# Expert results of three passes stored in slot order and gathered back by token tile

**Trace summary.** One profiled execution on the slowest core, in us unless ns is written; L12 is line 12 of the kernel. 1 busy time (PEld: TensorE's weight loads), 2 busy tenths in 40 slices (PEclk: granted clock), 3 DMA queues, 4 the chain that ended last, 5 costly groups with the idle time before them and its releaser, 6 DMA issues.

```text
span 431.0 us, 9447 instructions
## 1 busy us (share of the span) xinstructions
PE 296.2 (69%) x2552; PEld 241.5 (56%) x2552; DVE 284.4 (66%) x1397; ACT 217.7 (51%) x617; POOL 193.0 (45%) x209
## 2 busy tenths in 40 slices
PE   0723988993977768950485378089997668988840
PEld 0722977982952457720234262058877667977730
DVE  4676683371846996889899988998539683326220
ACT  1741766461877956412650445036645855765620
POOL 2005677777670067532000000067774217778772
PEclk9999999896975999995598558569999979998995
DMA  6941125225110012130000030012124303255310
GB/s 214 419 143 28 48 52 148 53 46 148 43 53 12 3 44 50 40 110 1 0 1 0 2 97 1 0 39 56 54 52 137 105 10 108 75 170 151 73 42 0
DMA packets 27904, 30.46 MB, mean 71 GB/s; under 512 B 4414, under 2 KB 23104, under 8 KB 27600
## 3 DMA queue, kind: packets, MB, share of 16 engines
q1 hardware_dynamic: 21600, 16.74, 12.0%
q0 software_dynamic: 6256, 13.12, 11.7%
HBM read 17.98 MB, written 12.32 MB: 70 GB/s over the span
## 4 chain that ended last, share of the span: by engine, by line
PE 35%; DVE 31%; ACT 9%; issue 9%; POOL 8%; DMA 6%; DVEq 1%; ACTq 0%; POOLq 0%; SPq 0%
PE y_ps L603 12%; DVE state L1215 6%; DVE step_pf L1211 5%; PE h_ps L589 4%; POOL y_rows L446 3%; PE h_ps L591 3%; PE h_ps L590 3%; PE h_ps L523 3%; DMA xs<-x_rows,from_row 3%; DMA step_pf<-last_rows,from_row 3%; ACT xn L705 2%; PE shared L651 2%; POOL out L440 2%; DVE stats L880 2%; DVE x L1124 2%
## 5 line engine op out<-in xcount | busy, mean ns | idle before, releaser
L758 ACT ACTIVATE hT<-h_ps,b 128x128 f32<-128x128 f32 x368 | 104.9, 368 | 54.3 <-PE h_ps L591 53.0
L430 POOL DMA_INDIRECT xs<-x_rows,from_row x69 | 67.6, 980 | 137.6 <-DVE from_row L1053 117.2
L603 PE MATMUL y_ps<-w,hT 128*128 x736 | 108.2, 292 | 8.7 <-DVE xs L1115 4.2
L603 PEld LDWEIGHTS y_ps<-w,hT 128*128 128x128 f32 x736 | 93.3, 199 | 14.2 <-issue 11.5
L446 POOL DMA_INDIRECT y_rows<-xs,to_row x69 | 69.8, 1011 | 62.6 <-DVE xs L1115 44.2
L589 PE MATMUL h_ps<-xT,w 128*128 128x128 f16 x368 | 74.4, 229 | 8.1 <-ACT xT L748 7.0
L591 PE MATMUL h_ps<-xT,w 128*128 128x128 f16 x368 | 74.3, 229 | 0.0
L590 PE MATMUL h_ps<-xT,w 128*128 128x128 f16 x368 | 73.8, 228 | 0.0
L748 ACT ACTIVATE xT<-xT_ps 128x256 f16<-128x256 f16 x92 | 35.7, 391 | 39.4 <-PE xT_ps L576 39.0
L505 PE MATMUL shared<-ident,xn 128*128 128x128 f32 x96 | 22.2, 379 | 46.1 <-ACT xn L705 46.1
L1215 DVE TENSOR_REDUCE state<-step_pf 128x16 f32<-128x48 f32 x256 | 51.1, 199 | 3.8
(11 more groups left out here) (122 smaller groups left out, 462.7 us busy)
## 6 DMA issues: line engine op xcount, KB each, us to landing
x_rows<-xhl SPq DMA_DIRECT2D x12, 256.0 KB, 3.1
xhl<-y_rows SPq DMA_DIRECT2D x12, 256.0 KB, 3.4
x<-x_in SPq DMA_DIRECT2D x8, 256.0 KB, 7.7
step_pf<-w_in SPq DMA_DIRECT2D x1, 2048.0 KB, 10.1
w<-w_in SPq DMA_DIRECT2D x1, 2048.0 KB, 15.4
xs<-x_rows,from_row POOLq DMA_INDIRECT x69, 3.4
y_rows<-xs,to_row POOLq DMA_INDIRECT x69, 2.3
last_rows<-x SPq DMA_DIRECT2D x4, 256.0 KB, 2.9
```

Source lines behind the costliest of these rows:

```text
L430: pool.indirect_dma_start(out=to[:, i, :], out_offset=None, in_=rows, in_offset=bass.IndirectOffsetOnAxis(ap=from_row[p][:, i:i + 1], axis ...
L603: ins = pe.matmul(y_ps[i % 2][:, 0:D], hT[i % 2][:, c * P:(c + 1) * P], flat[:, bass.ds(e * F + c * D, D)], start=(c == 0), stop=(c == FC ...
L758: act.activation(hT[i % 2][:, c * P:(c + 1) * P], h_ps[i % 2][:, c * P:(c + 1) * P], ACT.Gelu, bias=b1[:, bass.ds(e * FC + c, 1)], scale=1 ...
```

**Old kernel.**

| what | before |
|---|---|
| median of 3 runs | 431.28 us (431.11 to 434.15) |
| span of the profiled execution | 431.0 us |
| TensorE busy | 296.2 us (69%) |
| VectorE busy | 284.4 us (66%) |
| ScalarE busy | 217.7 us (51%) |
| GpSimd busy | 193.0 us (45%) |
| fetches of passes 0 to 2 (L430), x69 | 67.6 us, 980 ns each |
| scatters of passes 0 to 2 (L446), x69 | 69.8 us, 1011 ns each |

**Computes.**

```python
def _L0_ffn_ref(x, W1, b1, W2, b2, Wr, br):
    logits = x @ Wr + br
    idx = jnp.argmax(logits, axis=-1)
    gates = take_along_axis(softmax(logits), idx)
    for ei in range(8):
        h = gelu(xf @ W1[ei] + b1[ei])
        y = h @ W2[ei] + b2[ei]
        out = out + y * (gf * (idxf == ei))[:, None]

def step(x, inp):                      # 256 steps, one after the other
    z_new = d_t * (S_t * z - DT * A_t * S_t * y)
    y_new = d_t * (DT * S_t * z + S_t * y)
    x_new = concatenate([z_new, y_new]) + F_t

x = x + 0.5 * ffn(layernorm(x))
x = x + attn(layernorm(x))             # projections, the scan, output product
x = x + 0.5 * ffn(layernorm(x))
```

**Change tried.** The scatters of passes 0 to 2 and the loads of token rows go. SyncE stores the results of a pass in slot order, as plain transfers of up to four tiles. When a pass is stored in full, GpSimd issues 16 indirect DMAs, one for each block of 128 tokens, that gather its results into token order (`to_tokens`). The fetches of a pass's tiles are no longer woven with scatters: GpSimd issues all 23 of pass 0, then 8 of pass 1, the token gathers of pass 0, the other 15 of pass 1, the token gathers of pass 1, the 23 of pass 2, the token gathers of pass 2, and only then those of pass 3, 12 ahead of its scatters. The half of pass 1's combine that GpSimd did is now VectorE's, and the order of work on TensorE, ScalarE and VectorE around passes 0 and 1 is laid anew. The diff, cut to its core:

```diff
-AHEAD = 6
+AHEAD = 12
+FIRST_OF_1 = 8
+Y_GROUPS = [(0, 4), (4, 8), (8, 12), (12, 16), (16, 20), (20, 22), (22, NS)]
...
-    ("tiles", 0, 0, 11), ("norm", 1, 0), ("tiles", 0, 11, 12), ("norm", 1, 1), ("tiles", 0, 12, 13),
-    ("norm", 1, 2), ("tiles", 0, 13, 14), ("norm", 1, 3), ("tiles", 0, 14, 16),
-    ("logits", 1), ("tiles", 0, 16, 18), ("rank", 1), ("tiles", 0, 18, NS), ("inverse", 1),
-    ("tiles", 1, 0, 9), ("columns", 0, 0), ("columns", 0, 1), ("gate", 1),
-    ("columns", 0, 2), ("columns", 0, 3), ("proj", 0, 0), ("proj", 0, 1), ("proj", 0, 2),
-    ("tiles", 1, 9, NS), ("outputs", 0, 0), ("outputs", 0, 1),
+    ("tiles", 0, 0, 9), ("norm", 1, 0), ("tiles", 0, 9, 10), ("norm", 1, 1), ("tiles", 0, 10, 11),
+    ("norm", 1, 2), ("tiles", 0, 11, 12), ("norm", 1, 3), ("tiles", 0, 12, 13),
+    ("logits", 1), ("tiles", 0, 13, 15), ("rank", 1), ("tiles", 0, 15, 19), ("inverse", 1), ("tiles", 0, 19, NS),
+    ("tiles", 1, 0, FIRST_OF_1), ("columns", 0, 0), ("columns", 0, 1), ("tiles", 1, FIRST_OF_1, 11),
+    ("columns", 0, 2), ("gate", 1), ("columns", 0, 3), ("proj", 0, 0), ("proj", 0, 1), ("proj", 0, 2),
+    ("tiles", 1, 11, NS), ("outputs", 0, 0), ("outputs", 0, 1),
...
-        y_rows = [nc.dram_tensor(f"y_rows{h}", [TOK + NS * P, D], F32).ap() for h in range(H)]
+        y_slots = [nc.dram_tensor(f"y_slots{h}", [NS * P, D], F32).ap() for h in range(H)]
...
-            def load_y(p):
-
-                sp.wait_ge(y_scattered[p], 16 * NS)
-                for g in range(G4):
-                    sp.dma_start(y_tok[p % H][:, 4 * g:4 * g + 4, :],
-                                 y_rows[p % H][0:TOK].rearrange("(n p) d -> p n d", p=P)[:, 4 * g:4 * g + 4, :])\
-                      .then_inc(y_loaded[p][g], 16)
+            def store_y(p, lo, hi):
+
+                if p >= H and lo == 0:
+                    for g in range(G4):
+                        sp.wait_ge(y_loaded[p - H][g], 64)
+                for a, b in Y_GROUPS:
+                    if lo <= a < hi:
+                        sp.wait_ge(y_copied[p], b)
+                        sp.dma_start(y_slots[p % H].rearrange("(i p) d -> p i d", p=P)[:, a:b, :],
+                                     ys[p % H][:, a:b, :]).then_inc(y_stored[p], 16)
...
             store_rows(0)
+            store_y(0, 0, 8)
             store_rows(1)
-            load_y(0)
-            load_y(1)
+            store_y(0, 8, NS)
+            store_y(1, 0, NS)
             store_rows(2)
+            store_y(2, 0, 12)
             store_last_x()
+            store_y(2, 12, 16)
             store_rows(3)
-            load_y(2)
+            store_y(2, 16, NS)
             store_out()
             sp.wait_ge(out_stored, 16 * G4)
-            sp.wait_ge(y_scattered[PASSES - 1], 16 * NS)
+            sp.wait_ge(out_scattered, 16 * NS)
...
             def gather(p, i):
 
                 if i == 0:
-                    pool.wait_ge(rows_ready[p], 1)
+                    if p == PASSES - 1:
+                        pool.wait_ge(rows_ready, 1)
+                    else:
+                        n = use_of[("inverse", p)]
+                        pool.wait_ge(shared_drained[n % 2], n // 2 + 1)
                     pool.wait_ge(x_stored[p], 16 * G4)
                     if p == PASSES - 1:
                         pool.wait_ge(x_put, 16 * G4)
                     elif p >= H:
-                        pool.wait_ge(y_scattered[p - H], 16 * NS)
+                        pool.wait_ge(y_stored[p - H], 16 * len(Y_GROUPS))
...
-            def scatter(p, i):
-
-
+            def scatter(i):
+
+                p = PASSES - 1
                 pool.wait_ge(y_copied[p], i + 1)
-                if p == PASSES - 1:
+                pool.indirect_dma_start(
+                    out=out.rearrange("h n p d -> (h n p) d"),
+                    out_offset=bass.IndirectOffsetOnAxis(ap=to_row[:, i:i + 1], axis=0),
+                    in_=last_x[:, i, :], in_offset=None, bounds_check=H * TOK - 1, oob_is_err=False)\
+                    .then_inc(out_scattered, 16)
+
+            def to_tokens(p):
+
+                pool.wait_ge(y_stored[p], 16 * len(Y_GROUPS))
+                for n in range(NB):
                     pool.indirect_dma_start(
-                        out=out.rearrange("h n p d -> (h n p) d"),
-                        out_offset=bass.IndirectOffsetOnAxis(ap=to_row[p][:, i:i + 1], axis=0),
-                        in_=last_x[:, i, :], in_offset=None, bounds_check=H * TOK - 1, oob_is_err=False)\
-                        .then_inc(y_scattered[p], 16)
-                    return
-                pool.indirect_dma_start(
-                    out=y_rows[p % H], out_offset=bass.IndirectOffsetOnAxis(ap=to_row[p][:, i:i + 1], axis=0),
-                    in_=ys[p % H][:, i, :], in_offset=None).then_inc(y_scattered[p], 16)
-
-            def combine(p, g):
-
-
-                tiles = slice(4 * g, 4 * g + 4)
-                pool.wait_ge(gates_ready[p], 1)
-                pool.wait_ge(y_loaded[p][g], 16)
-                y, rows = y_tok[p % H][:, tiles, :], x[p % H][:, tiles, :]
-                link(pool.tensor_tensor(y, y, gate[p][:, tiles, :].broadcast_to([P, 4, D]), ALU.mult))
-                pool.tensor_tensor(rows, rows, y, ALU.add).then_inc(combined, 1)
+                        out=y_tok[p % H][:, n, :], out_offset=None, in_=y_slots[p % H],
+                        in_offset=bass.IndirectOffsetOnAxis(ap=slot_of[p][:, n:n + 1], axis=0))\
+                        .then_inc(y_loaded[p][n // 4], 16)
 
             def gathers(p, tiles):
                 for i in tiles:
                     gather(p, i)
 
-            def there_and_back(p, ahead):
-
-                for i in range(NS):
-                    if i + ahead < NS:
-                        gather(p, i + ahead)
-                    scatter(p, i)
-                    yield i
-
-            gathers(0, range(AHEAD))
-            for i in there_and_back(0, AHEAD):
-                pass
-            gathers(1, range(AHEAD))
-            for i in there_and_back(1, AHEAD):
-                pass
-            for g in range(G4 // 2, G4):
-                combine(1, g)
-            gathers(2, range(2 * AHEAD))
-            for i in there_and_back(2, 2 * AHEAD):
-                if i == LAST_BEFORE:
-                    gathers(3, range(2 * AHEAD))
-            for i in there_and_back(3, 2 * AHEAD):
-                pass
+            gathers(0, range(NS))
+            gathers(1, range(FIRST_OF_1))
+            to_tokens(0)
+            gathers(1, range(FIRST_OF_1, NS))
+            to_tokens(1)
+            gathers(2, range(NS))
+            to_tokens(2)
+            gathers(3, range(AHEAD))
+            for i in range(NS):
+                if i + AHEAD < NS:
+                    gather(3, i + AHEAD)
+                scatter(i)
...
+                ins = dve.tensor_scalar(from_row[p][:], found, -1.0, 0.0, ALU.add, ALU.max)
+                if p < PASSES - 1:
+                    drained(ins, use)
+                else:
+                    ins.then_inc(rows_ready, 1)
...
-                dve.wait_ge(y_loaded[p][g], 16)
+                dve.wait_ge(y_loaded[p][g], 64)
...
-                def rows(g):
-                    if h and g >= G4 // 2:
-                        yield 2
-                        dve.wait_ge(combined, g - G4 // 2 + 1)
-                    else:
-                        yield from combine(h, g)
-
-                return layernorm(h, PASSES + h, rows, by_turns=(h == 0))
+                return layernorm(h, PASSES + h, lambda g: combine(h, g), by_turns=(h == 0))
...
-            run_beside(copies(0, 0, 10), norm_1, 9)
-            run(norm_1, copies(0, 10, 15), choose(1), copies(0, 15, 17))
+            run_beside(copies(0, 0, 9), norm_1, 9)
+            run(norm_1, copies(0, 9, 12), choose(1), copies(0, 12, 14))
             place_1 = place(1)
             advance(place_1, 4)
-            run_beside(copies(0, 17, NS), place_1, 3)
-            run(place_1, index(1))
+            run_beside(copies(0, 14, 18), place_1, 6)
+            run(place_1, index(1), copies(0, 18, NS), copies(1, 0, 4))
             norm_0 = chain(first_norm(0), rows(0, PASSES, 1))
-            advance(norm_0, 6)
-            run_beside(copies(1, 0, 8), norm_0, 11)
+            advance(norm_0, 4)
+            run_beside(copies(1, 4, 7), norm_0, 4)
+            advance(norm_0, 36)
+            run_beside(copies(1, 7, 10), norm_0, 9)
             run(norm_0, gates(1), coefficients(0, 0, 32), matrices(0, 0, 32))
 
             steps_0 = scan(0)
@@ -1265,9 +1259,9 @@
             for _ in range(22):
                 advance(rest_0, 1)
                 advance(steps_0, 1)
-            run_beside(both(rest_0, copies(1, 8, 14), 8), steps_0, 1)
-            run_beside(copies(1, 14, NS), steps_0, 9)
-            advance(steps_0, 20)
+            run_beside(both(rest_0, copies(1, 10, 20), 4), steps_0, 1)
+            run_beside(copies(1, 20, NS), steps_0, 9)
```

(27 more changed lines are left out.)

**Effect.** The edit cost 8.3% of the run time.

The changed kernel took 468.67 us (median, 467.5 to 473.28), beside 432.71 us for the kernel before in the same rounds. The ratio is 1.0834, with a 95% interval from 1.0754 to 1.0914: clearly slower. In a second set of rounds, against 435.18 us, it took 468.57 us, a ratio of 1.0768 (1.0715 to 1.0821).

A forecast was written before the change was run, and what follows sets the result against it. GpSimd's issue queue sets the end: pass 2 stores landed 365.2 us, sixteen gathers to 385.5, 12 fetches and 34 further issues to 444.7, 7.9 us tail to 452.6; with earlier stages about +1, forecast 453.5 us, range 446 to 460.

The forecast's parts named there:

- the time before the scan: Up to the scan's start: pass 1 no longer waits for pass 0's scatters, but token rows come later; 0 to 3 us gained.
- At the end: After pass 2: its sixteen token gathers stand ahead of pass 3's fetches on GpSimd, ending the kernel 21.6 us later.
- the earlier stages nearly cancel: Stages before the end: 0 to 3 us gained at the scan's start, about 3 lost at the second norm; net about +1.
- the arrival of the last: Before the scan: tokens for the attention norm arrive four gathers at a time, the last near 117 us instead of 103.
- The middle of the scan: Second norm: VectorE waits some 5 us for token gathers and takes eight combines, but loses slow ones; about 3 us lost.

**Why the prediction was wrong.**

The direction was right, slower, but not the size: 453.5 us was forecast, in a range of 446 to 460, and the kernel took 468.67 us, 15.2 us more. One step, the time before the scan, had 0 to 3 us gained where 14.4 were lost, and that is the miss. The trace times below are those of a second profiled execution of the changed kernel, unless they are said to be of the first.

**The main cause of the outcome** is the sixteen token gathers, the indirect transfers that bring the results of a pass into token order. One engine, GpSimd, issues all indirect transfers one behind the other, one every 1.25 to 1.3 us. The gathers of a pass can only start when the pass is stored in full, and they then stand as one block of 20 us in front of the tile fetches that TensorE needs next. It costs at two places. The order alone is about half of it: with two more fetches of pass 1 and twelve of pass 3 put ahead of the gathers the kernel took 452.01 us instead of 468.57, beside 435 us before. The other half is the gathers themselves, which make GpSimd's last row of issues longer and bring the token rows to VectorE late.

- **At the end, 21.1 us, forecast as 21.6.** The forecast laid 16 token gathers, 12 fetches and 34 further fetches and scatters one behind the other, from the landing of pass 2's stores, 79.5 us in all. That held: the row took 80.1 us. From the last copy of pass 2 to GpSimd's last issue it took 61.1 us before and 82.2 us after. Of the 21.1 us, 10.7 are the longer row (62 issues in 80.1 us, before 52 in 69.4), and 10.4 its later start: 2.1 us behind that copy, where it had been 8.3 us ahead of it. With pass 2 alone put back to scatters the stretch was 59.8 us and the kernel took 448.08 us (ratio 1.033 instead of 1.077 to 1.083). With the twelve first fetches of pass 3 put ahead of the sixteen gathers, TensorE's waits for fetches of pass 3 fell from 25.9 us to 12.0. The kernel took 460.44 us, and in the trace gained about what GpSimd's row started earlier (10.2 us), since the row of 62 issues kept its length, 79.1 us beside 80.1, without a pause. So the row sets the end, and not TensorE's wait.
- **Before the scan, 14.4 us lost. Here is the step that failed.** The forecast said that the earlier stages nearly cancel, with 0 to 3 us gained at the scan's start. It followed the token rows to the attention norm, and put the arrival of the last near 117 us, about right: the last of these gathers was issued at 117.8 us in the first execution and at 115.1 in the second. It did not follow the tile fetches behind the same block of gathers. The new order has TensorE compute eight tiles of pass 1 ahead of the norm's transposes and GpSimd fetch eight. But TensorE's program transposes tile i + 2 right behind the first product of tile i, so eight tiles need ten fetches. The ninth was issued only behind the sixteen gathers, at 119.03 us in the first execution; TensorE, which takes its work in order, stood idle 11.7 us. VectorE had the copy of such a tile in its program in the middle of the norm and stood idle 12.5 us (first execution). With ten fetches ahead of the gathers and nothing else changed, this wait of TensorE was gone, the scan started 6.9 us earlier (146.3 us against 153.2) and the kernel took 461.23 us (ratio 1.0597). Other traces say the same: with eight fetches the scan started at 152.1 and 153.2 us in two more kernels, with ten at 146.2 us in one more.
- **The rest of the scan's lateness is the slow arrival of the token rows, and how they are used.** Before, the rows came by plain loads, and VectorE waited 6.0 us once; now they come four gathers, 5 us, at a time. The forecast had seen that arrival but not that the norm's two halves are woven on VectorE, a step of one and a step of the other in turn, so that the scale by which the norm multiplies the first half is made behind the last group. With ten fetches and the two halves computed one after the other the scan started at 141.3 us and the kernel took 455.29 us (ratio 1.0472). Of the 14.4 us, 6.9 went with the fetches, 5.0 when the halves were no longer woven, and 2.5 are left, for which no run was made; they are no more than two executions of one kernel differed by.
- **The middle of the scan was nearly right.** A loss of about 3 us was forecast. VectorE did wait for token gathers, 4.3 us in two waits, but from the first scan step to the last it took 176.0 us beside 175.3, 0.7 us more. VectorE was busy for 3.3 us less in that stretch (151.2 us beside 154.5), and that paid for most of the waiting. Of the 3.3 us, 1.0 is in the combines, which add a tile's result, times its gate, to x: sixteen took 5.0 us together, where the eight of the kernel before had taken 6.0, some of them up to 1.35 us beside GpSimd's own arithmetic. The forecast's loss was some 2 us too high here.

By the ratios to the kernel before, pass 2 put back to scatters gives back 0.044, and ten fetches with the norm's halves one after the other 0.030, of the 0.077 that were lost. If the two add, they are nearly the whole; no run has both.

What the change was to gain was there, but off the path: GpSimd's indirect issues went down by 21, and the first fetch of pass 1 came at 86.4 us instead of 99.1. The time went into the next wait.

The Trainium skill, page "Perfetto Trace Analysis", section "DMA Instruction — SWDGE (GPSIMD)", says that the end of such an instruction in a profile is the end of writing its descriptors and not of moving the data. The trace agrees: the row of the ninth fetch of pass 1 ends, in the first execution, at 119.97 us, and TensorE starts on its data at 121.55, 1.6 us later.

The page "DMA: Bandwidth & Descriptors" of the Trainium skill, section "Anatomy of one DMA — SWDGE (gpsimd) path", fits such a transfer as 2.0 us plus its bytes at 436 kB per us; by that a token gather of 64 KB takes 2.15 us, an estimate from that page. In the chain of waits of the first execution, the last token gather of pass 1 took 2.52 us from its issue to VectorE's use of it, 0.4 us more. So one gather's own latency is small, and sixteen issues at 1.25 us, 20 us in a row, are what is paid.

**What to carry to other kernels.**

When transfers of two kinds share one issuing engine, lay out its whole queue by time, and check for each consumer when its own item comes up, not only for the one that the change is about. A block of sixteen issues at 1.25 us is a 20 us closed door for whatever stands behind it, even though each transfer takes under 3 us.

Count what an in-order engine asks for with its lookahead: a loop over eight tiles that prepares tile i + 2 needs ten. A fetch count that matches the loop count looks right and is two short.

A saving in the number of issues helps only in the stretch where the issuing engine ends last. Here GpSimd lost 21 issues over the kernel, but at the end, where its row sets the time, it got ten more (62 instead of 52), and they no longer ran beside pass 2.

**What was not expected of the hardware.**

- The indirect issue mostly keeps its pace whatever it moves: token gathers of 64 KB and tile fetches, twice as large in pass 3, nearly all took 0.94 to 0.95 us with 0.30 us between them. Alternating with scatters, fetches took 0.97 us and scatters 1.01. A few single issues took longer, in the profile after one fetch 2.80 us (64.24 us) and one scatter 3.14 us (434.38 us); no run shows why.
- Plain arithmetic on GpSimd beside VectorE was dear for VectorE: while GpSimd multiplied and added, from 191.35 to 196.35 us of the profile before, the same combine took up to 1.35 us for each tile, and 0.3 us without. No run took that work away alone, so this stands by the two traces.
- Two executions of the same kernel differed by about 3 us at the first fetch of pass 1 (89.06 and 86.38 us), the later one at a granted clock of 0.86 between 65 and 90 us and the earlier at 1.00. In five other traces, of kernels whose edits all come later than this point, it stood at 85.1 to 85.7 us, with clocks of 0.93 and 1.00. A difference of that size in a single trace is not yet an effect of an edit.
